# A recommender tower on one core: experts on a pair of banks, a folded step-size product, paired SiLUs and a split copy

**Profiler page.** How to read it: one execution, slowest core, us unless ns; L and a number is a source line. 1 busy time by engine, 2 the same in 40 slices (tenths; PEclk the granted TensorE clock), 3 DMA queues, 4 the chain that set the end, 5 groups by cost and what they waited for, 6 DMA issues and landing times.

```text
span 994.5 us, 13681 instructions
## 1 busy us (share of the span) xinstructions
PE 768.0 (77%) x4876; PEld 369.8 (37%) x4896; DVE 644.2 (65%) x1428; ACT 610.3 (61%) x931; POOL 408.8 (41%) x372
## 2 busy tenths in 40 slices
PE   3478977769997789878977997699778866746656
PEld 1234533334552344433542444244334431322232
DVE  4162724894676867688787768886796478369421
ACT  1124556778567846885797578857786766446312
POOL 5202130365214743276257423751375158128302
PEclk9997988679997989997997999999899875956657
DMA  4111103650107620563068205810660075057000
GB/s 158 28 33 37 26 13 102 158 148 15 48 2 194 177 53 12 134 186 92 7 151 211 59 6 133 218 59 6 172 178 12 27 202 136 6 155 204 7 0 5
DMA packets 51572, 88.79 MB, mean 89 GB/s; under 512 B 10800, under 2 KB 14384, under 8 KB 51376
## 3 DMA queue, kind: packets, MB, share of 16 engines
q1 hardware_dynamic: 49968, 85.43, 31.8%
q0 software_dynamic: 1536, 2.49, 1.6%
HBM read 79.51 MB, written 8.39 MB: 88 GB/s over the span
## 4 chain that ended last, share of the span: by engine, by line
PE 48%; ACT 18%; DVE 15%; DMA 7%; issue 6%; POOL 3%; SPq 1%; another core or an unknown queue 1%; DVEq 0%; POOLq 0%; ACTq 0%
DMA dA<-d_scr 5%; ACT L505 5%; DVE hst L933 5%; PE pB L1225 5%; PE pB L1234 4%; PE pD L1301 4%; PE pC L1266 3%; ACT P L565 3%; PE pA L1106 2%; PE pD L1309 2%; ACT hid L572 2%; PE pA L1126 2%; ACT dA L634 2%; POOL ln_rs L448 2%; ACT hidb L652 1%
## 5 line engine op out<-in xcount | busy, mean ns | idle before, releaser
L483 POOL TENSOR_TENSOR hc<-hst,Cr 128x512 f32<-128x512 f32 x128 | 201.9, 1579 | 81.5 <-DVE hst L933 76.0
L505 ACT ACT_TABLE_LOAD x122 | 156.5, 1283 | 2.9 <-PEq L1408 0.7
L933 DVE TENSOR_TENSOR_SCAN hst<-dA,pC 128x512 f32<-128x512 f32 x128 | 154.9, 1212 | 3.5 <-ACT dA L634 2.1
L448 POOL TENSOR_TENSOR ln_rs<-ln_ve,neg_half 128x4 f32<-128x4 f32 x56 | 61.8, 1105 | 211.6 <-DVE ln_ve L706 182.2
L920 DVE TENSOR_TENSOR pC<-dX,Br 128x512 f32<-128x512 f32 x128 | 102.0, 800 | 13.9 <-DMA dX<-d_scr 10.8
L475 POOL TENSOR_TENSOR acc<-acc,ye 128x256 f32<-128x256 f32 x56 | 44.2, 789 | 158.6 <-DVE ye L877 157.9
L634 ACT ACTIVATE dA<-dA,a_neg 128x512 f32<-128x512 f32 x128 | 89.3, 717 | 26.6 <-DMA dA<-d_scr 26.1
L572 ACT ACTIVATE hid<-pB,wts 128x512 f32<-128x512 f32 x128 | 80.9, 683 | 37.5 <-PE pB L1225 37.2
L774 DVE TENSOR_REDUCE nmax<-pA 128x1 f32<-128x512 f32 x128 | 83.3, 684 | 28.6 <-PE pA L1106 28.2
L1234 PE MATMUL pB<-hid,wts 128*64 128x256 f32 x512 | 75.5, 418 | 25.5 <-ACT hid L572 25.4
L565 ACT ACTIVATE P<-pA 128x512 f32<-128x512 f32 x118 | 70.4, 597 | 39.6 <-PE pA L1126 27.3
(11 more groups left out here) (264 smaller groups left out, 1321.7 us busy)
## 6 DMA issues: line engine op xcount, KB each, us to landing
dA<-d_scr SPq DMA_DIRECT2D x128, 256.0 KB, 3.9
dX<-d_scr SPq DMA_DIRECT2D x128, 256.0 KB, 4.6
d_scr<-hc SPq DMA_DIRECT2D x16, 256.0 KB, 2.0
wts<-in_weights SPq DMA_DIRECT2D x1, 3184.0 KB, 10.0
qk_scr<-P SPq DMA_DIRECT2D x16, 192.0 KB, 2.7
KS<-qk_scr SPq DMA_DIRECT2D x48, 64.0 KB, 2.4
QS<-qk_scr SPq DMA_DIRECT2D x8, 192.0 KB, 2.9
QS<-qk_scr SPq DMA_DIRECT2D x8, 128.0 KB, 3.0
```

The lines of the kernel that those rows point to most:

```text
L448: g.tensor_tensor(ln_rs[:, n, :], ln_ve[:, n, :], neg_half[:, :], ALU.pow).then_inc(sem[side + "_rstd"], 1)
L483: g.tensor_tensor(hc[:, k, :], hst[:, k % 2, :], Cr[:, :], ALU.mult).then_inc(sem["hc_ready"], 1)
L505: nc.scalar.preload_act_table_set(name)
L933: v.tensor_tensor_scan(hst[:, k % 2, :], dA[:, k % RA, :], pC[:, k % 2, :], 0.0, ALU.mult, ALU.add).then_inc(sem["scanned"], 1)
```

**Old kernel.**

| | before |
|---|---|
| median of three runs | 997.19 us (990.79 to 998.39) |
| the profiled execution: its time, and its span | 996.29 us, 994.5 us |
| PE (matmuls) busy | 768.0 us, 77% of the span |
| DVE busy | 644.2 us, 65% |
| ACT busy | 610.3 us, 61% |
| POOL busy | 408.8 us, 41% |
| PE busy from 460 to 580 us, rows overlapped | 106.23 of 120 us, granted clock 0.94 |
| PE busy from 900 to 995 us, the last row alone | 63.23 of 95 us, granted clock 0.64 |

**Computes.**

```
h = L0_tok(x)                                            # stage T
h = h + L0_attn(layernorm(h))                            # stage A
h = h + L0_ffn(layernorm(h))                             # stage B
h = h + L1_attn(layernorm(h))                            # stages C, E and the first half of D
h = h + L1_ffn(layernorm(h))                             # the second half of D
...
# in L1_attn (Mamba), DI = 128, DTR = NS = 16
xi, z = split(x @ in_proj_w.T + in_proj_b)
xi = silu(causal_conv(xi) + conv_b)
dt, Bs, Cs = split(xi @ x_proj_w.T, [DTR, DTR + NS])
dt = softplus(dt @ dt_proj_w.T + dt_proj_b)              # the step size
h_t = exp(dt * A) * h_(t-1) + dt * Bs * xi;  y_t = sum_n h_t * Cs
y = (y + xi * D_ssm) * silu(z)
...
# in L1_ffn, 8 experts, the best 2 of them by the router
for e in range(8):
    h = gelu(xn @ W1[e] + b1[e]);  y = y + (h @ W2[e] + b2[e]) * w_full[..., e, None]
```

**Change tried.** Banks T and D become one pair, `pTD`. The experts of D no longer use the padded `xz`: tokens stay on 64 + 64 partitions (`x6`), the first matmul becomes two of 64 partitions, one for each half and each into its own bank, and the router's logits are computed in the same way. In the last row experts alternate between `pTD` and `pA`; in the row before it, which had two single banks in turn, they have `pTD` alone. The weights of the tokens (`mask1`) are broadcast and copied out in two rounds of 1024 columns, not four of 512. New waits let T's use of the pair and the experts' use of it exclude each other: `logit1` of row b waits for the last normalization of T in row b + 4, and `tok` of row b waits for the last expert of row b - 5.

The two step-size matrices are multiplied once on chip into `w_step`, 128 x 128, so that each row has one matmul in place of a matmul, a copy and a matmul. The SiLU of z moves from `inproj` to `conv`, next to the SiLU of xi. The copy of the attention maxima's rows into `QS` is halved between VectorE and ScalarE. All five strings of `ORDER` are new.

```diff
-    if stage == "D" and row >= LAST - 1:
+    if stage == "D" and row == LAST:
...
-        pT, pA, pB, pC, pD = (ctx.enter_context(nc.psum_tensor(f"p{c}", [128, k, 512], fp32)) for c, k in (("T", 1), ("A", 2), ("B", 2), ("C", 2), ("D", 1)))
+        pTD, pA, pB, pC = (ctx.enter_context(nc.psum_tensor(f"p{c}", [128, k, 512], fp32)) for c, k in (("TD", 2), ("A", 2), ("B", 2), ("C", 2)))
+        pT, pD = pTD[:, 0:1, :], pTD[:, 1:2, :]
...
-        def moe_banks(b):
+        def fc_banks(b):
             return [D0, T0] if b >= LAST - 1 else [D0]
-        def mask_banks(b):
-            return [A0, A1, B0, B1] if b == LAST else [D0]
+        def moe_pair(b, e):
+            return pA if b == LAST and e % 2 else pTD
+        def mask_pair(b):
+            return pB if b == LAST else pTD
...
  ScalarE
+            def msplit(b):
+                a.wait_ge(sem["max_turned"], nth("max_turned", b))
+                act(QS[96:128, 2:4, :], turned[96:128, 2:4, :], ACT.Copy).then_inc(sem["max_in2"], 1)
...
             def inproj(b):
-                table("silu_and_others")
                 a.wait_ge(sem["in_done"], nth("in_done", b))
                 act(xip[:, DC - 1:].rearrange("p (x c) -> p x c", x=2), pC[:, :, 0:HALF], ACT.Identity, bias=w("b_inx")).then_inc(sem["xi_ready"], 1)
-                act(sz[:, :].rearrange("p (x c) -> p x c", x=2), pC[:, :, HALF:S], ACT.Silu, bias=w("b_inz")).then_inc(sem["sz_ready"], 1)
             def conv(b):
                 table("silu_and_others")
+                a.wait_ge(sem["conv"], nth("conv", b, DC - 1))
+                act(sz[:, :].rearrange("p (x c) -> p x c", x=2), pC[:, :, HALF:S], ACT.Silu, bias=w("b_inz")).then_inc(sem["sz_ready"], 1)
                 a.wait_ge(sem["conv"], nth("conv", b))
                 act(u[:, :], cv[:, 1, :], ACT.Silu, bias=w("conv_b")).then_inc(sem["u_ready"], 1)
             def xproj(b):
-                a.wait_ge(sem["xdt_done"], nth("xdt_done", b))
-                act(dtl[0:DTR, :], pC[0:DTR, 0, :], ACT.Copy).then_inc(sem["dtl_ready"], 1)
-                yield
...
  VectorE
             def split(b):
+                if b == 0:
+                    v.wait_ge(sem["step_made"], 1)
+                    v.tensor_copy(w_step[:, :], pC[:, 0, 0:128]).then_inc(sem["step_in"], 1)
...
-                v.tensor_copy(QS[96:128, :, :], turned[96:128, :, :]).then_inc(sem["max_in"], 1)
+                v.tensor_copy(QS[96:128, 0:2, :], turned[96:128, 0:2, :]).then_inc(sem["max_in"], 1)
...
             def ln6_out(b):
-                for x_ in range(2):
-                    last = ts(x6z[half(x_), x_, :], lnoD[half(x_), :], w("g_m", half(x_)), w("be_m", half(x_)), ALU.mult, ALU.add)
-                last.then_inc(sem["x6_ready"], 1)
+                ts(x6[:, :], lnoD[:, :], w("g_m"), w("be_m"), ALU.mult, ALU.add).then_inc(sem["x6_ready"], 1)
...
  TensorE
             def tok(b):
...
+                if b >= 5:
+                    pe.wait_ge(sem["y1e"], nth("y1e", b - 5))
...
             def qkv(b):
...
+                if b == 0:
+                    mm(pC[:, 0, 0:128], w("w_xdt", slice(0, DTR)), w("w_dt", slice(0, DTR)), start=True, stop=True).then_inc(sem["step_made"], 1)
...
             def logit1(b):
                 pe.wait_ge(sem["x6_ready"], nth("x6_ready", b))
-                for t in range(NT):
-                    last = mm(pD[:, 0, E * t:E * t + E], x6z[:, t // 2, 128 * (t % 2):128 * (t % 2) + 128], w("wr1"), start=True, stop=True)
+                if b + 4 < NB:
+                    pe.wait_ge(sem["lnT_out"], nth("lnT_out", b + 4))
+                for t in range(2):
+                    for x_ in range(2):
+                        last = mm(pTD[:, x_, E * t:E * t + E], x6[half(x_), 128 * t:128 * t + 128], w("wr1", half(x_)), start=True, stop=True)
...
             def xproj(b):
-                mm(pC[0:DTR, 0, :], w("w_xdt"), u[:, :], start=True, stop=True).then_inc(sem["xdt_done"], 1)
+                mm(pC[:, 0, :], w_step[:, :], u[:, :], start=True, stop=True).then_inc(sem["dtp_done"], 1)
                 mm(pC[:, 1, :], w("w_xb"), u[:, :], start=True, stop=True).then_inc(sem["xb_done"], 1)
             def dtproj(b):
-                pe.wait_ge(sem["dtl_ready"], nth("dtl_ready", b))
-                mm(pC[:, 0, :], w("w_dt"), dtl[:, :], start=True, stop=True).then_inc(sem["dtp_done"], 1)
-                yield
...
             def up1(b, e):
-                ring = moe_banks(b)
+                pair, n = moe_pair(b, e), 2 if b == LAST else 1
                 if e == 0:
                     pe.wait_ge(sem["lg1_in"], nth("lg1_in", b))
-                elif e >= len(ring):
-                    pe.wait_ge(sem["y1e"], nth("y1e", b, e - len(ring) + 1))
-                if e == len(ring) and len(ring) > 1 and mask_banks(b)[0] is D0:
-                    pe.wait_ge(sem["mbc1_in"], nth("mbc1_in", b))
-                mm(ring[e % len(ring)], w("w1_1", cols=(128 * e, 128 * e + 128)), x6z[:, :, :], start=True, stop=True).then_inc(sem["hid1_done"], 1)
+                elif e >= n:
+                    pe.wait_ge(sem["y1e"], nth("y1e", b, e - n + 1))
+                for x_ in range(2):
+                    last = mm(pair[:, x_, 0:HALF], w("w1_1", half(x_), (128 * e, 128 * e + 128)), x6[half(x_), :], start=True, stop=True)
+                last.then_inc(sem["hid1_done"], 1)
```

More of the change, by code:

```diff
@@ L47 @@
     ("w_qk", 128), ("w_v", 128), ("wr0", E), ("w1_0", 9 * F0), ("w2_0", 18 * D),
-    ("w_inx", 128), ("w_inz", 128), ("w_xdt", 16), ("w_xb", 128), ("w_xc", 128), ("w_dt", 128), ("w_out", 64),
+    ("w_inx", 128), ("w_inz", 128), ("w_xdt", 128), ("w_xb", 128), ("w_xc", 128), ("w_dt", 128), ("w_out", 64),
     ("fc1", 256), ("fc2", 128), ("wr1", E), ("w1_1", E * F1), ("w2_1", E * D),
@@ L124 @@
[L124 to L128, removed]
+        "TTTTTTTTTTTTATTTTAATAATAATAATAAATAAAAATATAAATAAAAAAAAAAAAAAAATATATATATABTBTBTBBBTBBBBTBTAABBAATBAABB"
@@ new lines @@
+        "AABABAABAABTAABBATBBATBATCACAACACAAAAAAAAAATATAAAAACATCATABTBBBBTBTBBTAABAAABAAABATAABTAABAABABBABTA"
+        "TBTBTBAAAAAAAAAAAAACACBACCABTAACATDABDABTADBADBTCDBCTDBCTDBCDBBAADCAABDCAADBAADABAABAADABAABDBABABDB"
+        "ADAAADADADAAAAAAAAAAAAADBADBABADBDACBDCCBCDBDCBDBDBDCAABDACADABADABCTDBTDACTDBTBAADACBDTCDBAATBAADAB"
+        "TDTBDABDTBADATDTAADAATADAADABABAAAAAAAAADADBADBDADBADBDDCCDBCDBCDBDCBDBADABADCBADCAADBAADBCATDBTDCTD"
+        "BTBAADACABDCTDBAATBADBTADBTDABTDBATDATDAAAADTAADBDABAAAAAAAADAADBADBADADBDABDDBDCCBDCCDBDCBDBDAABDCA"
@@ L129 @@
+        "BDCAADBAADBACTDBTDCTDBTABADACBDTCDBAATBAADABTDTBDABDTBADATDTAADAATADAADABABAAAAAADAAADBADBADDBDABDAD"
+        "BDCCBDCDBCDBDCBDBDCBADACADBAADBACABDAADBADACAADABDBADBADBADBADBDCDACDAADAADADAAABDBDADADAADABDBDAAAA"
+        "ADABDBADBABDBDCCBDCCBDCBDBDBDCBDCBDBCDBBDCBDBBBDBDBBDBBDBBDCBDCBBDBDBDBBDDBDDDDDDDDDDDDDDDDCCDCCDCDC"
+        "DCDCDCDDDDCDCDDDDDDDDDDDDCDDDCDDDDCDDDCDDCDDDDDDDDDDDDDDDDDDDDDDDDDDDDDDDDDD"
     ),
     "Activation": (
-        "TTTTTTAAAATTTTTAAAAAAATAAAAAAAAAAAAAAAAAABAATTBBBTBBTBTBBBBBBTBAAAAAAAAACATAAAAAACCAACCACAACACATTTTA"
@@ L132 @@
[L132 to L136, removed]
@@ L137 @@
-        "BDEBDDCBBDBCDBCBCCCBDBDBDCDCBBDBBEEEBDDEEDDDDEDEEDEEEDEEEDEEDDCDDCDCCCCDDDCDCDEEEEDDDEDEDDDEDEEEDEED"
-        "DEEEDDEDDDDDDDDDDDDDDDDDDDDD"
+        "TTTTTTAAATTTTTTAAAAAAAAAAAAAAAAAAAAAAAAATTTABATATBBBBBTBBBBBBTBBAATACAAAAAACAAAAAAAAAAATAAAAACTCCTCA"
+        "BACABBTBBEEBEEBTBEBEBAATTBEEEAEAAAEAAAEAAAEAAEAEAAEAAABTAAAATABDBAADBACTDDDBCBCCCDBCBCBBBDDAABAEDEAA"
+        "EAEAADADAAAEAAEAAAEAAAEEAAAEAEAEDBEEEEBDBDAAABDBDBDCDBTBDCTCBTCCDBCBCDBTDTDBAAEEEAEDTAAAAAAAAEAEAABD"
+        "DEAAAEAAAEAAAAAEBDEEDEEDBDEEAADBADBDBDBDCDBTBDCTCBTCCBDCBCDBTDTAADBEEEAEAATDAAAAAAAEBEEAADDEAAAAEAAE"
@@ L139 @@
+        "AAAAEADBEEDEDEBDEAADBADBDBDBDCDTBBDCTCBTCCDBCBCDBTDTDBAAEEEAEDTAAAAAAAAEAEAABDDEAEAAAAAEAAAAEADBDEEE"
+        "DEBDEEDBAADABDBDBDCDBBDCBDBDBDBAADCACCDAACAAACAAAAAADBDEEDEAEDAADAAAEBDEEEAAAEAAEDBEEEEDBEEBDBDBDBDC"
+        "DBBBCBBDBDBBDCDBBCCCCDBBBDDEEEEDDDEDEEDEEDEEDEEDEEDEDCDCDDDCDCCCCDDDEEEDEDDEDEEEDEEDEEEDEEDEDDDDDDDD"
+        "DDDDDDDDDDDD"
     ),
     "DVE": (
-        "TTTTTTTTTTTTAAAATAAAAAATAAAAAAAAAAAAAAAAAAAATATTTTTTTTAAAAAAAABTBBBBBBBBBBBBBBTAAAABAAAAATBAAABAAATA"
-        "AABTBAAATTAAAABABTATTTBCTCCCCCCCCCCCCAATAAAACBAACCBBCBBBBBBBBBBBCCBCCAAACAAAAAAAAAACBAAACAAACBAAACAA"
@@ L143 @@
[L143 to L152, removed]
+        "TTTTTTTTTTTTAAAATAAATAAAAAAAAATAAAATAAAAAAATATATAATTTTATAAATAABAABBTBBBBBBBBBTBTBBTTTBAAAAAATTTBAAAB"
@@ new lines @@
+        "AAAAAAABAABAAAABAATAABABCCCCCCCTAAACATCCATABCTAABBCTBCBTBBBBBBBBBBTTTTAAAAAAACCAAACAAABAAACCAAABAAAC"
+        "ACABACACTACCBCCTCCBCCCCCCCCCCCCCCCCCBCCCATABDATATDTDBTAAAABCTDBBTTCCTBBBDBCBCBCBCBBBAAADBDBDAAACADAA"
+        "AAACDAAAADCAAAAACBAACADADADCDBDADDDDDDBCCCCCDCCCCCCCCCCCCCCCCCCCCADCBCACCACBDACCAABDAACCBDCBDAAABDAC"
+        "AAABBAADABBCCBBDBBBBBBTBAACCDCBCAAADADTCCAAACCAAACADACABATDABDDTDTTTCCDCTCCDCDTTCTDCDCDCDCDDBDCDCDCD"
```

(70 more changed lines are left out.)

29 lines of the change are left out of this document (12 added, 17 removed).

**Outcome.** The kernel now needs 0.87% less time.

The changed kernel took 986.09 us (median of 14 runs, 981.31 to 992.40), the kernel before 998.05 us beside it (14 runs, 985.06 to 1011.04). The ratio is 0.9913 with a 95% interval of 0.9889 to 0.9937: 0.9% faster, some 9 us. The ratio compares only executions in the chip's faster state, so it is not the quotient of the two medians. The forecast was 965 us, 32 us less than the 997.19 us known then, and the time lies 21 us above it.

The account below looks back on a forecast made before the run. Rows overlap and TensorE, in its fixed order, was nearest to being the bound. Gains of 20, 7, 7 and 2 us make 36 us; less 4 us given back, this led to 965 us, range 935 to 996 us.

Parts of the forecast that it names:

- the experts' first matmul: Experts' matmuls on TensorE: 0.69 us less for each of 64 experts, 44 us of TensorE's time, 20 us at the end.
- pairing the two SiLUs: ScalarE's table loads: side by side the SiLUs save two 1.28 us loads a row, 20 us in all, 7 us counted.
- the step size: Each row loses a matmul and a 0.57 us copy, 15 us in eight rows, half hidden by fixed turns: 7 us.
- the mask copies: Copies of the tokens' weights: fewer of them give perhaps 2 us.
- the bank pair: Pair shared by T and D, and last row but one, whose experts lose their second bank: 4 us given back.
- the one on tables and the step size: SiLUs' table loads and the step size's matmul and copy: 7 us saved by each.
- The prediction's first premise: Where the change acts: TensorE holds 48% of the chain; ScalarE's table loads and transfers share most of the rest.
- The term of the experts: Experts' first matmul: 1.29 us falls to 0.60 us each; 40 us of chain on that line should halve, 20 us.
- The rival named for the other side: New turns and exclusion of T and D put T's latency and decays' transfers into every row: 1010 us; slower's chance 0.12.

**Why the prediction was wrong in size.**

The direction was right: the kernel got faster, by 0.9% and not by the forecast 3.2%. That falls within 1%, which had a chance of 0.12. The 986 us lie inside the stated range of 935 to 996 us, but its upper end was nearly the time of the kernel before, so this says little. The forecast of 32 us was added up from 20 us for the experts' first matmul, 7 us for pairing the two SiLUs, 7 us for the step size and 2 us for the mask copies, less 4 us for the bank pair.

The main cause of the gain is the split of the experts' first matmul, shown by undoing it alone: with the matmuls padded again the kernel took 1001.58 us against 986.09 us. The gain is small because the SiLUs and the step size, forecast at 14 us, brought 1.3 us in the old kernel, and because the new turns, the bank pair, the mask copies and the split copy together cost about 8 us. The chain of runs from the old kernel to the new one accounts for the whole. Each step is a quotient of two runs' ratios to the kernel before (0.01 is 10 us); in brackets is what it would be at the ends of its interval.

| step | forecast | measured |
|---|---|---|
| SiLUs side by side, step size by one product (in the old turns) | -14 us | -1.3 us (0.9987; -6 to +3) |
| then new turns, bank pair, mask copies, split copy | +4 - 2 us, the split copy at nothing | +8 us (1.0068 / 0.9987 = 1.008; +2 to +14) |
| then experts' first matmul split | -20 us | -15 us (0.9913 / 1.0068 = 0.985; -20 to -11) |

The step that failed most was the one on tables and the step size. It said that side by side the SiLUs would save two loads of 1.28 us in each row, 20 us in all; that the chain holds 50 us (5% of the span) of the 156.5 us of loads, about a third, which makes 7 us; and that the step's matmul and copy are worth 7 us more. With only the SiLUs moved in the old kernel 10 loads went, not 16, and the time was 996.78 us against 993.78 us. A kernel-wide share of the chain of waits was laid on loads that were picked out in one stretch, without a look at who waited for whom in that stretch. Behind each of the two loads that went there, ScalarE still waited for TensorE, 0.75 and 0.54 us, and the SiLU of xi started 8.45 us after the input projection's copy in place of 7.86 us, since the SiLU of z now stands ahead of it. TensorE was busy for 21.5 of 22 us there, at the full clock. In six of the eight rows it was busy for less, 13 to 20 us, and for those the cause is not shown row by row. That the chain's share is no price is also seen in the changed kernel: 12 loads fewer, and their share went up from 5% to 7%.

The prediction's first premise, that the table loads and transfers share most of what TensorE leaves of the chain, was a misreading too. By engine the chain of the kernel before reads:

```profile
PE 48%; ACT 18%; DVE 15%; DMA 7%; issue 6%; POOL 3%; SPq 1%; another core or an unknown queue 1%; DVEq 0%; POOLq 0%; ACTq 0%
```

Table loads (5%) and transfers (7%) are 12 of the other 52%.

Still the two parts are not idle in the change. In the new turns, undoing them and the split copy of attention's maxima costs 34 us (1035.23 against 1001.58, both with the experts padded). The new turns take a row of stage C from the copy after its input projection to VectorE's product of step size and xi in 16.2 us (465.7 to 481.9 us), where the old ones took 24.2 us (481.5 to 505.7); over the eight rows it is 179.6 against 199.6 us. With the three parts undone the same row took 22.7 us and the eight rows 205.4 us: the extra loads and the copy no longer fit. How much of the 34 us is the split copy's was not tried. What the parts are worth depends on the fixed order around them, and a fixed order made for the one does not price the other.

The term of the experts was right in kind and too large. TensorE was to lose 44 us on their first matmul and lost 27.5 us from the old kernel to the new (85.0 to 57.5 us busy), or 33.3 us against the padded matmuls in the new turns (90.8 us). Of the 20 us expected at the end 15.5 came. The forecast took mean prices, 1.29 us for an expert before and 0.60 us after, and a mean price holds for one mix of clocks. Where TensorE had the full clock, an expert took 1.13 us padded and 0.70 us split; at half the clock it took 2.08 and 1.22 us. So the split saves 0.43 us an expert at the full clock and 0.86 us at half of it, where the forecast had 0.69 us. By these durations 15 of the 64 ran at about half the clock in the old kernel, and 26 of 64 in the new one: a part of what the split saved came back as slower matmuls. The price was also taken from groups of eight records, which at the full clock took 1.14 us, 0.14 us a record; the experts' groups of four took 0.18 us a record. In busy time the split measured 90.8 / 57.5 = 1.58x, at the full clock 1.13 / 0.70 = 1.6x. The Trainium skill, "TensorEngine Tiling (Array Packing)", section "Theoretical Speedup", gives up to 2x for 64 rows. The trace stays below that.

Left out of the sum altogether was the granted clock. The median of its executions went from 0.862 (before) over 0.841 (changed, but with the experts padded) to 0.829 (changed), and within the changed kernel's executions 0.846 went with 981.31 us and 0.820 with 992.40 us. Attention's value matmuls, untouched by the change, went from 718 to 910 ns. That the clock by itself costs time is shown in the last row's tail alone, from its residual sum to the last copy, where TensorE ran at 1.2 GHz: 48 all-zero products put ahead of its waits took the tail from 60.0 to 49.1 us and its clock from 0.51 to 0.93, and the kernel from 986.09 to 978.51 us. Without those products the split gained nothing in the tail, which lasted 58.3 us in the old kernel at a clock of 0.60, 55.4 us with the experts padded in the new turns at 0.75, and 60.0 us in the changed kernel at 0.51, in one execution of each. The clock was 0.51 where TensorE waited between single steps and 0.93 once the waits were filled. The Trainium skill, "TensorE: Matmul & The Clock Gate", section "What's actually happening", says that the gate's state follows how busy the engine has been. This trace agrees. For the stretches with several rows it stays open how much of the loss is the clock's: there, all-zero products in attention's second pass raised the clock from 0.829 to 0.864 at an unchanged time (987.85 us).

The rival named for the other side, 1010 us because the shared bank pair puts stage T's latency and the decays' transfers into every row, did not happen. Before the logits' matmul, TensorE waited for T's normalization for 0.2 us in the whole execution (total, times, longest):

```profile
PE pTD L1185 <- DVE x L724: 0.2, 1, 0.2
```

The decays' transfers hold 4% of the chain, before 5%. Whether the pair costs something through the turns that it forces was not tried apart from them.
